# Later loads of the ternary weights, the rope table and b2; ternary weights made by VectorE; fewer first zero products; a new order

**Trace summary.** How to read it: one execution, slowest core, us unless ns; L and a number is a source line. 1 busy time by engine, 2 the same in 40 slices (tenths; PEclk the granted TensorE clock), 3 DMA queues, 4 the chain that set the end, 5 groups by cost and what they waited for, 6 DMA issues and landing times.

```text
span 218.6 us, 6852 instructions; the slowest of 8 cores (216.2 to 218.6 us)
## 1 busy us (share of the span) xinstructions
PE 198.9 (91%) x2573; PEld 125.9 (58%) x2573; DVE 171.5 (78%) x574; ACT 127.6 (58%) x262; POOL 82.3 (38%) x136
## 2 busy tenths in 40 slices
PE   7999599999789999999898999999689999999782
PEld 2567455666455675586465446776556656665371
DVE  0389479999999999999988989999750999950572
ACT  2233637467545368369567536786457778789720
POOL 8810112369976505725325313534042110031161
PEclk9999979999999999999999999999957999999999
DMA  5978001233000000260331250000034000000001
GB/s 138 261 144 270 20 5 44 57 86 98 20 0 0 5 0 1 62 142 26 89 91 39 61 106 5 3 4 3 1 110 95 4 4 4 5 4 3 0 12 39
DMA packets 16944, 11.26 MB, mean 51 GB/s; under 512 B 7045, under 2 KB 16005, under 8 KB 16773
## 3 DMA queue, kind: packets, MB, share of 16 engines
q1 hardware_dynamic: 16848, 10.64, 19.4%
q0 software_dynamic: 64, 0.18, 0.5%
HBM read 6.90 MB, written 2.23 MB: 42 GB/s over the span
## 4 chain that ended last, share of the span: by engine, by line
DVE 35%; PE 35%; issue 13%; ACT 5%; DMA 4%; POOL 4%; SPq 1%; DVEq 0%; POOLq 0%; ACTq 0%
DVE scratch L1568 11%; PE ps_acc L1010 5%; DVE mx L1571 5%; PE ps_st L1021 4%; PE ps_acc L1003 3%; PE ps_s L1021 3%; PE ps_s L1018 3%; ACT probs L1134 3%; PE ps_st L1095 3%; PE ps_st L1027 3%; DVE x L1359 3%; DMA queries<-mrow 2%; PE ps_st L1018 2%; PE ps_pt L897 2%; DVE r L1422 2%
## 5 line engine op out<-in xcount | busy, mean ns | idle before, releaser
L1134 ACT ACTIVATE probs<-ps_st 128x512 f32<-128x512 f32 x152 | 84.5, 595 | 39.3 <-PE ps_st L1095 27.0
L1568 DVE CUSTOM_DVE_ANT_0 scratch<-ps_s,causal 128x256 bf16<-128x256 f32 (+3 forms) x128 | 63.2, 515 | 7.7 <-PE ps_s L1018 6.2
L1571 DVE TENSOR_REDUCE mx<-ps_s 128x1 f32<-128x512 f32 x64 | 43.8, 684 | 6.7 <-PE ps_s L1021 6.2
L1275 POOL TENSOR_SCALAR_AFFINE_SELECT probs<-probs 128x512 f32<-128x512 f32 (+1 forms) x40 | 21.9, 551 | 70.3 <-ACT probs L1134 69.7
L1018 PE MATMUL ps_s<-KT,queries 96*128 96x512 f32 (+2 forms) x96 | 33.3, 414 | 0.9 <-DVE mx L1568 0.3
L1095 PE MATMUL ps_st<-queries,KT 98*128 98x512 f32 x72 | 29.8, 458 | 2.5 <-DMA queries<-mrow 2.5
L1018 PEld LDWEIGHTS ps_s<-KT,queries 96*128 96x128 f32 x96 | 17.3, 193 | 11.6 <-DVE mx L1568 5.5
L1021 PE MATMUL ps_st<-QZ,KF 103*32 103x256 bf16 x464 | 22.3, 281 | 1.0 <-ACT probs L1134 0.3
L1003 PE MATMUL ps_acc<-probs,V 128*9 128x128 f32 x576 | 23.0, 281 | 0.0
L1010 PE MATMUL ps_acc<-probs,V 128*32 128x256 f32 (+1 forms) x320 | 22.0, 365 | 0.0
L1010 PE MATMUL ps_acc<-probs,ones 128*32 128x256 f32 (+1 forms) x320 | 21.4, 358 | 0.0
(11 more groups left out here) (171 smaller groups left out, 304.5 us busy)
## 6 DMA issues: line engine op xcount, KB each, us to landing
queries<-QHL SPq DMA_DIRECT2D x24, 64.0 KB, 2.1
rope<-rope_in SPq DMA_DIRECT2D x1, 1024.0 KB, 9.7
keys<-kq SPq DMA_DIRECT2D x8, 128.0 KB, 1.9
KF<-keys SPq DMA_DIRECT2D x4, 256.0 KB
packB<-packB_in SPq DMA_DIRECT2D x1, 963.0 KB, 10.4
xT<-xT_in SPq DMA_DIRECT2D x2, 256.0 KB, 6.2
xr<-xr_in SPq DMA_DIRECT2D x1, 512.0 KB, 16.3
packB<-packB_in SPq DMA_DIRECT2D x1, 512.0 KB, 7.6
```

The source lines that it names most:

```text
L1134: act.activation(probs[:, e % PROBS_RING, :], ps_st[e % ST_RING][:, :], ACT.Exp, scale=SCALE[GROUPS[E_STEPS[e][0]][0]]).then_inc(st_free, 1)
L1275: return pool.affine_select(out=view, in_=view, compare_op=ALU.is_ge, fill=0.0, base=0, pattern=[[0, heads], [1, P]], channel_multiplier=-1)
L1568: dve.tensor_tensor_reduce(out=scratch[:, m % 2, 0:w], in0=src, in1=(causal0, causal1)[l][:, 512 - w:512], scale=1.0, scalar=LOWEST, op0=A ...
L1571: dve.reduce_max(dst, src, axis=AX.X).then_inc(s_free, 1)
```

**Timings so far.**

- median of 3 runs: 221.64 us (219.91 to 224.16)
- the profiled execution: 220.34 us
- its span, slowest core: 218.6 us (all cores 216.2 to 218.6)
- TensorE busy: 198.9 us, 91%
- VectorE busy: 171.5 us, 78%
- ScalarE busy: 127.6 us, 58%
- GpSimd busy: 82.3 us, 38%
- chain of waits: VectorE 35%, TensorE 35%, issue 13%, ScalarE 5%, DMA 4%, GpSimd 4%
- VectorE in 40-60, 60-100, 100-140, 140-180, from 180 us: 19.23, 38.05, 36.12, 29.92, 22.26 us busy
- TensorE in 0-10, 10-20, 20-30, 30-40 us: 8.48, 9.16, 7.53, 9.83 us busy
- granted clock in these four: 1.00, 1.00, 0.83, 1.00

**Computes.**

```python
def _ternary(w):
    scale = jnp.maximum(jnp.mean(jnp.abs(w)), 1e-08)
    w_t = jnp.clip(jnp.round(w / scale), -1.0, 1.0)
    return w + jax.lax.stop_gradient(w_t - w)

x = L0_attn_x
# causal attention, 8 heads of 128, 2 key-value heads through a latent of 32
x = _layernorm(x + _L0_attn_ref(x, wq, wk_down, wv_down, wk_up, wv_up, wo))
# rows and rhs rounded to int8 with their own scales, product, scaled back
x = _layernorm(x + _L0_ffn_ref(x, rhs))
# causal attention, 16 heads of 8, rope on queries and keys
x = _layernorm(x + _L1_attn_ref(x, W_KQV, W_O))
# h = gelu(x @ ternary(W1).T + b1); h @ ternary(W2).T + b2;  W1 (512, 128), W2 (128, 512)
x = _layernorm(x + _L1_ffn_ref(x, W1, b1, W2, b2))
```

**Modification.** The loads of the ternary weights ("W"), of the rope table (in two parts) and of b2 become steps of the order: they are issued after the first row of maxima has been moved. The scratch for the ternary weights moves from its own memory into that of `QH` and `QL`, so the absolute values are taken only after all eight moves of the queries have landed; the layer 1 buffers `x3`, `x3b`, `r2` get memory of their own. VectorE makes the ternary weights in four instructions each. The 15 first zero products become 8, and 5 before the first product of keys. The model in the scheduler knows a port that VectorE and GpSimd share, and all numbers of `BONUS` and `EARLY` are new.

```diff
+ROPE_LOADS = (slice(0, 1), slice(1, PAIRS))
-WARM_UP = 15
-KEEP_WARM = {}
+WARM_UP = 8
+KEEP_WARM = {"K (0, 0)": 5}
-TERNARY = (1650, 3060, 1130, 1130)
+TERNARY = (420, 700, 650, 650)
+SHARED = {"split": 200, "scale": 400, "norm1": 0, "norm2": 300, "norm3": 0, "norm4": 0, "FF": 450, "rot": 0, "r1": 0, "p3": 0, "rhs": 0, "SUM": 340, "ternary": 0}
...
-        return (("pool", TERNARY[a[1][1]]),)
+        return (("dve", TERNARY[a[1][1]]),)
...
+        return [{"W": lambda: (("move", "X", 0), 0), "rope": lambda: (("move", "W", 0), 0), "b2": lambda: (("move", "W", 0), 0), ...
+        "abs": lambda: [moved("W", 0)] + [moved("Q", (g, j)) for g in range(KV0) for j in range(REP)],
...
+    chains += [[("move", "W", 0), ("move", "rope", 0), ("move", "rope", 1), ("move", "b2", 0)]]
...
 BONUS = {
...
 EARLY = {
...
-        tern, x3, x3b, r2 = views("tern", (0, (3, FF), F32), (0, (PAIRS, D), F32), (PAIRS * D, (PAIRS, D), F32), (2 * PAIRS * D, (PAIRS, D), F32))
+        x3, x3b, r2 = sb("x3", [P, PAIRS, D]), sb("x3b", [P, PAIRS, D]), sb("r2", [P, PAIRS, D])
...
-            sp.wait_ge(in_B, 16)
-            sp.dma_start(packB[:, late:], packB_d[:, late:]).then_inc(in_W, 16)
-            sp.dma_start(rope[:, :, :, :], rope_d).then_inc(in_rope, 16)
-            sp.dma_start(b2[:, :], b2_d.rearrange("(a n) -> a n", a=1).to_broadcast([P, D])).then_inc(in_b2, 16)
             for _, name, arg in ORDER["sp"]:
...
+                elif name == "W":
+                    sp.dma_start(packB[:, late:], packB_d[:, late:]).then_inc(in_W, 16)
+                elif name == "rope":
+                    of = ROPE_LOADS[arg]
+                    sp.dma_start(rope[:, of, :, :], rope_d[:, of]).then_inc(in_rope, 16)
...
                     act.wait_ge(in_W, 16)
+                    for g in range(KV0):
+                        for j in range(REP):
+                            act.wait_ge(qt_in[g][j], 16 * 3)
...
-                elif kind == "part" and a[0] == "ternary":
-                    (k, n), sign, less = a[1], tern[:, 0, :], tern[:, 1, :]
-                    w = parts[("w1", "w2")[k]]
-                    if n == 0:
-                        pool.wait_ge(scale_done, 1)
-                        then(pool.tensor_scalar(sign, w, wsc[:, 4 + k:5 + k], None, ALU.is_gt))
-                    elif n == 1:
-                        then(pool.tensor_scalar(less, w, wsc[:, 6 + k:7 + k], None, ALU.is_lt))
-                        then(pool.tensor_tensor(less, less, sign, ALU.subtract))
-                    elif n == 2:
-                        then(pool.tensor_tensor(sign, less, w, ALU.add))
-                    else:
-                        then(pool.tensor_tensor(w, w, sign, ALU.subtract))
-                        pool.sem_inc(tern_done, 1)
...
+                elif name == "ternary":
+                    (k, n), sign, less = arg, tern[:, 0, :], tern[:, 1, :]
+                    w = parts[("w1", "w2")[k]]
+                    if n == 0:
+                        then(dve.tensor_scalar(sign, w, wsc[:, 4 + k:5 + k], None, ALU.is_gt))
+                    elif n == 1:
+                        then(dve.scalar_tensor_tensor(less, w, wsc[:, 6 + k:7 + k], sign, ALU.is_lt, ALU.subtract))
+                    elif n == 2:
+                        then(dve.tensor_tensor(sign, less, w, ALU.add))
+                    else:
+                        then(dve.tensor_tensor(w, w, sign, ALU.subtract))
+                        dve.sem_inc(tern_done, 1)
```

More of the change, by code:

```diff
@@ L184 @@
 LANDS = {
-    "WQ": 7200, "K": 7200, "V": 8500, "WVO": 20000, "rhs": 19300, "QD": 7200, "Q": 8500, "abs": 21300, "Y": 20000,
+    "WQ": 4200, "K": 6750, "V": 9000, "WVO": 15000, "rhs": 15000, "QD": 6750, "Q": 9200, "Y": 17000,
 }
-LANDED = {"Q": 1500, "X": 1300, "KA": 1430, "KB": 1430, "KW": 2100, "QC": 1800, "QA": 2600, "QS": 1800}
-ISSUE = {"Q": 1900, "KA": 1050, "KB": 950, "KW": 480, "QC": 1450, "QA": 1750, "QS": 1450, "out": 380}
-WARM_UP = 15
-KEEP_WARM = {}
+LANDED = {"Q": 1500, "X": 1300, "KA": 1430, "KB": 1430, "KW": 2100, "QC": 1800, "QA": 2600, "QS": 1800, "W": 4000, "rope": 5000, "b2": 2500}
+ISSUE = {"Q": 1900, "KA": 1050, "KB": 950, "KW": 480, "QC": 1450, "QA": 1750, "QS": 1450, "out": 380, "W": 400, "rope": 600, "b2": 1500}
+WARM_UP = 8
+KEEP_WARM = {"K (0, 0)": 5}
 COST = {
@@ L198 @@
     "V": (("pe", 1734), ("act", 500)), "WVO": (("pe", 445), ("dve", 335)), "RHS": (("pe", 72), ("dve", 140)),
-    "RSB": (("pe", 240), ("dve", 198)), "SUM": (("pe", 119), ("dve", 380)), "X": (("pe", 113), ("act", 174)), "F": (("pe", 440), ("dve", 485)),
+    "RSB": (("pe", 240), ("dve", 198)), "SUM": (("pe", 119), ("dve", 600)), "X": (("pe", 113), ("act", 174)), "F": (("pe", 440), ("dve", 485)),
     "FE": (("pe", 110), ("dve", 330)),
@@ L298, in needs_of @@
             return [r("Q", arg[0])]
-        return [{"out": lambda: p("norm4", arg), "KA": lambda: p("p1", arg), "KB": lambda: p("p2", arg), "KW": lambda: p("p3", arg), "QC": lambda: moved("KA", arg),
+        return [{"W": lambda: (("move", "X", 0), 0), "rope": lambda: (("move", "W", 0), 0), "b2": lambda: (("move", "W", 0), 0), "out": lambda: p("norm4", arg), "KA": lambda: p("p1", arg), "KB": lambda: p("p2", arg), "KW": lambda: p("p3", arg), "QC": lambda: moved("KA", arg),
                  "QA": lambda: moved("KB", arg), "QS": lambda: moved("KW", arg)}.get(name, lambda: r(name, arg))()]
@@ L311, in needs_of @@
         "XT": lambda: [p("norm2", arg), p("rhs")],
-        "KS": lambda: [r("XT", arg)] + ([p("rot", arg - 1)] if arg else []), "QS": lambda: [r("XT", arg)], "V1": lambda: [r("XT", arg)],
+        "KS": lambda: [r("XT", arg), moved("rope", min(arg, 1))] + ([p("rot", arg - 1)] if arg else []), "QS": lambda: [r("XT", arg)], "V1": lambda: [r("XT", arg)],
         "own": lambda: [p("norm2", arg)] + ([p("own", arg - 1)] if arg else []), "rot": lambda: [r("KS", arg), r("QS", arg)] + ([p("p3", arg - 1)] if arg else []),
         "p1": lambda: [p("rot", arg)] + ([moved(name, arg - 2) for name in ("KA", "KB", "KW")] if arg >= 2 else []), "r1": lambda: [p("p1", arg)], "p2": lambda: [p("r1", arg)], "p3": lambda: [p("p2", arg)],
-        "A1": lambda: [r("F", NG0 + arg)] + ([r("FE")] if arg == PAIRS - 1 else []), "Z": lambda: [r("A1", arg), p("own", arg)], "norm3": lambda: [r("Z", arg)], "XT3": lambda: [p("norm3", arg)],
+        "A1": lambda: [r("F", NG0 + arg)] + ([r("FE")] if arg == PAIRS - 1 else []), "Z": lambda: [r("A1", arg), p("own", arg)], "norm3": lambda: [r("Z", arg), moved("b2", 0)], "XT3": lambda: [p("norm3", arg)],
         "O": lambda: [r("H", (mlp_first(arg), FK - 1)), p("ternary", (1, 3))], "norm4": lambda: [(("late", LATE.index(("O", arg))), 0) if arg in MLP_SLOTS else r("O", arg)],
@@ L388, in names_of, with shared_port @@
     return name, f"{name} {of}"
+def shared_port(step, n):
+    if stages(step)[n][0] != "dve":
+        return None
+    return SHARED.get(step[1])
 def engine_orders():
@@ L417, in engine_orders @@
     line = {}
+    port = [0, 0]
     def switch(step, n):
@@ L458, in engine_orders @@
         parts = stages(step)
-        now = max(ready, clock[engine] + switch(step, n))
+        now = clock[engine] + switch(step, n)
+        if step[0] == "round" and n == 0 and KEEP_WARM.get(f"{step[1]} {step[2]}", 0):
+            now = max(now, held[banks[-PT_RING]] + 157 if len(banks) >= PT_RING else 0) + 216 * KEEP_WARM[f"{step[1]} {step[2]}"]
+        now = max(now, ready)
+        shares = shared_port(step, n)
+        if shares is not None:
+            now = max(now, clock["pool"] - shares)
+        elif engine == "pool" and now >= port[0]:
+            now = max(now, port[1])
         end = clock[engine] = now + parts[n][1]
+        if shares is not None:
+            port = [now + shares, end]
         if engine == "pe" and setting(step):
@@ L483 @@
 BONUS = {
[4 rows of a table removed]
-    "FE": 38100, "H": -275200, "O": 96300, "exp": -400, "values": -130600, "max": 50600, "split": 565700, "X": 720700, "rhs": -400, "RHS": -267600,
-    "RSB": -28000, "abs": -330700, "SUM": -113700, "ternary": 16300,
[4 rows of a table added]
+    "take_end": -183800, "FE": 100200, "H": 29700, "O": -120900, "exp": 104700, "values": -265300, "max": 67800, "split": 1720100, "X": 299000,
+    "rhs": 51900, "RHS": -438100, "RSB": -38900, "abs": -13800, "SUM": 116500, "ternary": -337500,
 }
 EARLY = {
[88 rows of a table removed]
[86 rows of a table added]
 }
@@ L652, in two_blocks @@
         xr = sb("xr", [P, TILES, D])
-        QH, QL, hT = views("QHL", (0, (KV0, T - PAIR * DIRECT), F32R), (KV0 * (T - PAIR * DIRECT), (KV0, T - PAIR * DIRECT), F32R), (0, (FK, PAIRS, P), F32))
+        QH, QL, tern, hT = views("QHL", (0, (KV0, T - PAIR * DIRECT), F32R), (KV0 * (T - PAIR * DIRECT), (KV0, T - PAIR * DIRECT), F32R),
+                                 (0, (2, FF), F32), (0, (FK, PAIRS, P), F32))
         kq3 = sb("kq3", [P, 2, PIECES, PAIR + P], BF16)
@@ L865, in _ @@
```

(7 more changed lines are left out.)

**Predicted.** It took loads to bound the kernel early and VectorE from 40 to about 107 us. Its terms, 3 + 0.5 + 2 - 1 = 4.5 us off 221.6, gave a forecast of 217.0 us, range 213.5 to 220.5.

**Outcome.** Change in run time: +2.9%.

The changed kernel takes 227.21 us, median of four runs (225.94 to 229.03), against 221.12 us (219.91 to 224.16) before: a ratio of 1.029, 95% interval 1.016 to 1.043. It is slower by some 6 us. The profiled execution took 229.03 us, with a span of 227.2 us on its slowest core.

The account below looks back on a forecast made before the run.

Parts of the forecast that it names:

- The wait for the first row of maxima: TensorE stands 2.47 us while the row's DMA queues behind 1.5 MB not needed yet; with half clock after, 2.5 to 3.5 us won.
- The start: First weights land at 3.87 us but 15 zero products hold TensorE until 6.94; fewer win only about 0.5 us.
- The ternary work: Moved from GpSimd to VectorE: 2 us won; VectorE pays at most 5.4 us, charged 1 us as most can lie behind 107 us.
- the pair of VectorE instructions that took 1.43 us, and 0.49 later: Sign that ternary work on GpSimd holds VectorE up: the same pair takes 1.43 us beside it and 0.49 later.
- the limit from 40 to 107 us: VectorE bounds the kernel from 40 to about 107 us, busy 95% of that stretch.
- The new order: New order of the whole kernel: worth between -2 and +2 us, which no row tells.
- The other side: Strongest way to slower: ternary work in VectorE's full stretch (+5.4 us), late loads delaying next rows 2.5 us; slower by over 2%: 0.07.

**Why the prediction was wrong.**

The prediction was 217.0 us, 4.5 us faster; the kernel became 6 us slower, 227.2 us.

The main cause is where the loads were put. The row maxima of the scores are moved by DMA, one short row for each group of heads, into the queries, and TensorE cannot go on to the next products of that group before. Ternary weights and the first part of the rope table, 768 KB, were issued right in front of the second such row. On the slowest core of the profiled run that row was in use 6.3 us after its issue (3.1 us for the row before it); TensorE stood 2.62 us, fell to half clock (granted 0.50 from 35 to 40 us) and had its fourth set of maxima 7.1 us later than a core that waited only 0.82 us; before this wait it had been 0.5 us behind that core. With 15 zero products at the start in both, the kernel took 226.81 us with the loads there and 222.51 us with the loads put back, ratios to the kernel before of 1.022 (1.013 to 1.031) and 1.006 (1.001 to 1.010). That pair prices the place of the loads at about 4.3 us. In the changed kernel as it is, the loads put back alone took the ratio from 1.029 to 1.014, and the 15 zero products as well to 1.006. These two are most of the loss; the share of the zero products alone lies within the intervals. The Trainium skill, page "DMA: Bandwidth & Descriptors", section "Queues, rings and completion order", says that on each DMA engine descriptors are consumed in ring order. By that rule a short transfer waits behind the bulk issued before it, and the trace agrees: on the slowest core the 256 KB of rope table issued at 25.90 us landed 6.3 us later, at 32.2, and the row was used at 32.71. On the quickest core the row was in use at 30.35 us and the table had landed whole at 30.85, so the order is not one of whole transfers.

Point by point:

- The wait for the first row of maxima was to go, with 2.5 to 3.5 us won. This is the step that failed. The wait was not removed but moved by one row. And in the new order there was nothing left to win at the first row: it is issued at 23.2 us or later, where the kernel before issued it at 18.4 to 19.4, and with the loads put back early in the changed kernel TensorE did not wait for it on any core. Its first use came at 26.4 us or later, against 23.0 to 24.9 before. With the late loads alone in the kernel before, the waits for the first row did go (1.0 us or more on seven cores became one core), and still the time moved by 0.5% only (ratio 0.995, 0.990 to 1.000). The 2.47 us were read from the core that waited longest and counted as if all had them (one had no wait, the others 1.3 to 2.3 us); the time is the slowest of eight, and it keeps only what the slowest gains.
- The start was to give 0.5 us. Most cores of the changed kernel did copy their first keys about 1 us sooner (7.3 to 7.9 us, against 8.2 to 9.2). But of the 32 cores profiled with 8 and 5 zero products, 10 copied theirs at 10.0 to 11.0 us, at half clock; of the 40 profiled with 15, none was later than 9.33 us. The products of zeros were counted as a delay only, not for what they did to the clock. The trace of the kernel before had the warning: all eight cores ran at half clock past their eighth zero product, and the clock rose between the ninth and the fourteenth.
- The ternary work was to gain 2 us and cost 1, as most of it can lie behind 107 us. It could, and it was not put there: all eight instructions ran at 56 to 76 us. They took 6.2 us against the upper bound of 5.4. Half of the idea held: VectorE's busy time rose by 1.9 us only, so some 4.3 us came back elsewhere. Of this the trace gives 2.6 us to five VectorE instructions that ran beside GpSimd's ternary work in the kernel before; for the rest it is not shown. The evidence that the prediction gave was misread: the pair of VectorE instructions that took 1.43 us, and 0.49 later, ran beside another GpSimd product (57.52 to 58.94 us), while the ternary work paused, and the change left that product on GpSimd. The Trainium skill, page "SBUF — State Buffer", section "SBUF: two separate sides", names the lock: VectorE and GpSimd share one pair of ports, and when a VectorE instruction in a 2-port mode or with two inputs in SBUF meets one of GpSimd, the one that starts first holds the pair for its whole length and the other waits. The trace agrees in kind: a scaling instruction of VectorE that began 0.1 us behind a ternary instruction of GpSimd of 1.14 us took 1.18 us, where the median of its kind is 0.38. Moved to VectorE's idle places the ternary work was worth 1.029 to 1.019 in the changed kernel and 1.006 to 1.003 once the other causes were gone; both steps are within their intervals.
- VectorE was named as the limit from 40 to 107 us. It is one of two. On most cores of the kernel before TensorE was busy just as fully (39.70 of 40 us from 60 to 100). With the 6.2 us of ternary work moved out of VectorE's full stretch, that stretch (fourth to seventh set of maxima) became only about 1.4 us shorter, 42.6 to 43.3 us instead of 44.0 to 44.5.
- The new order was given -2 to +2 us. On a core without a long wait the fourth set of maxima is 3 us ahead of the kernel before (38.1 us against 41.1), and by the ninth the lead is gone (116.8 against 116.4). The traces say where it went: from the seventh to the ninth set the kernel before takes 31.1 us on all eight cores, the changed one 34.1 to 37.4, and 34.0 to 36.8 with loads, zero products and ternary work all undone, so what loses there is the order, or the new places of the buffers, which came with it. No run tried one without the other.
- The other side was named: ternary work in the full stretch, late loads delaying the next rows, "about 225 us". It had the late loads right, the larger part, and was given 7%; the ternary work cost less than the 5.4 us it counted. What it lacked is that such a delay is not shared evenly: on the core with the longest wait the clock halved behind it, and 1.8 us more of waiting became 6.5 us.

What stays open: which cores stay at half clock at the start. The landing of the first weights does not sort them: in one run (loads put back, 8 zero products) a core whose weights had landed by 4.16 us was slow and one at 4.79 us was not. Open too is whether the late loads would have been harmless in the new order behind the second row of maxima; no run put them there.

**What to carry to other kernels.**

A late load is only free if nothing short and urgent is issued behind it in the same queue: look for the next small transfer that TensorE waits for, not only at the one that is freed. On eight cores read each wait on every core: an average gain on seven is worth nothing if the eighth draws a wait behind which TensorE's clock halves. Products of zeros ahead of the first data guard the start against half clock; cut them only with the first durations of all cores in view. A wait read in the old order is no gain in a new one before you know when the new order needs the data. And before you blame an instruction for slowing another, look at what ran beside it at that time.

**What the runs showed of the hardware.**

- Long waits of TensorE in the early part were followed by half clock for 3.4 to 10.2 us, whether the wait was for a DMA (2.62 us, then 10.2 at half clock; 3.44 us, then 6.8; 2.92 us, then 3.4) or for VectorE (2.93 us, then 6.8); one of 0.82 us was not. The core with the wait of 2.62 us fell 6.5 us further behind the one with 0.82 by its fourth set of maxima.
- At the start the page's clock row reads 1.00 while 512-column products of zeros follow each other at 0.43 us instead of 0.22; the durations tell, the row does not. In the kernel before, with 15 in one piece, the distance fell to 0.22 us behind the ninth to the fourteenth.
- Of 32 cores with 8 zero products and 5 more after the first weights, 10 stayed at half clock to 10 or 11 us; of 40 with 15 in one piece, none.
- Landing times differ between cores of one run: the first weights had landed between 3.74 and 5.14 us, and the second row of maxima cost TensorE less than 0.7 us on three cores, 0.82 to 1.04 us on four and 2.62 us on one.
